# Skewed reads of the position scores: issued unit by unit from POOL's queue instead of SP's

## The chip, the cores and the metric

The kernel runs on 8 cores of one Trainium2 chip. Each core takes 8 of the 64 batch entries; no data passes between cores. The metric is the device time of the slowest core, in microseconds (us).

## What is computed

A layer norm, a cross attention with relative position scores (16 heads of 8, 64 queries and 64 keys per batch entry), a residual, a second layer norm, and a feed-forward part in which each token uses one of 8 experts, with another residual:

```
qh, kh, vh = heads(layernorm(x) @ w_q), heads(ctx @ w_k), heads(ctx @ w_v)
ph = heads(pe @ w_p)
ac = einsum('bhtd,bhsd->bhts', qh + b_u, kh)
bd = left_shift(einsum('bhtd,hmd->bhtm', qh + b_v, ph))
attn = softmax(where(mask, (ac + bd) / sqrt(8), -inf))
x = x + (einsum('bhts,bhsd->bthd', attn, vh).reshape(...) @ w_o)
idx = argmax(layernorm(x) @ Wg + bg)
x = x + expert_idx(layernorm(x))        # gelu(x @ W1[e] + b1[e]) @ W2[e] + b2[e]
```

`left_shift` moves row i of the position scores by i places: what is read for query i starts one column further along than for query i - 1, so that a row-major copy read with a row step one shorter than the rows gives the shifted scores.

## The kernel before, in words

A core's 512 tokens make four tiles of 128 rows (two batch entries each), and each tile two halves of 8 heads: 8 units, u = 0 to 7. Of each unit:

- PE multiplies the position scores G (L557), DVE masks them from PSUM into `g_sb` (`gm`, L421).
- The masked scores go to DRAM with one extra zero column (`shifted_rows`, L230) and come back with rows that are one element shorter (`bd`, L239), once for each of the two batch entries of the tile (64 partitions each). This round trip makes the skew.
- PE multiplies the content scores S and adds the mask (L570, L575), DVE adds `bd` to S (`add`, L435) and takes the row maximum (`max`, L439), POOL subtracts the maximum (`sub`, L316), ACT takes the exponential (`exp`, L365), PE transposes the four blocks (`T`, L586), ACT copies them (`pT`, L368). Per tile, PE multiplies by the values (`PV`), DVE divides, PE projects, DVE adds the residual.
- Then the second norm, the gate and the experts (`U`, L653, and `Y`, L670) of each tile.

Every engine runs a list that was written out by hand (`PE_ORDER`, `DVE_ORDER`, `ACT_ORDER`, `POOL_ORDER`) in that order and waits in that order on semaphores. What matters here of these lists: on PE the transposes of unit 0 stand between S of units 2 and 3, T of unit 1 between S of units 4 and 5; S of unit u waits for addition u - 2, as two PSUM banks take turns. On DVE the masking of units 6 and 7 stands behind addition 0 and its maximum, and additions 2 and 3 stand ahead of their two maxima. On POOL, ahead of the subtractions, stand two powers for the first norm, the mask, and the splits of the expert biases (`bias`, to L310).

SP's queue loads all inputs but one, then carries the round trip, in this order: store of unit 0, store of 1, reads of 0, store of 2 and 3 in one, reads of 1, store of 4 and 5, reads of 2 and 3, store of 6 and 7, reads of 4 and 5, reads of 6 and 7. Each store waits for `gm`, each read for the landing of its own store (`g_out`), and SP issues nothing else while it waits. Addition u waits for the two reads of its unit or pair (`bd`, 32). The results leave on SP at the end.

Of the kernel before, what the change touches and what calls it, by code (L numbers as in the profile page):

```python
# [1 line left out]

# [11 lines left out]
B, T, D = 64, 64, 128  # L32
# [3 lines left out]
NT = NB * T // 128  # L36
# [45 lines left out]
    ("ohbe", 5), ("ohbe", 6), ("ohe", 2), ("ohbe", 7), ("gelu", 2), ("ohe", 3), ("gelu", 3),  # L82
]
POOL_ORDER = [
    ("root1", 0), ("root1", 1), ("mask", 0), ("bias", 0), ("sub", 0), ("sub", 1), ("sub", 2), ("sub", 3),
    ("sub", 4), ("sub", 5), ("root2", 0), ("sub", 6), ("sub", 7), ("root2", 1), ("mU", 1), ("root2", 2), ("mU", 3),
    ("root2", 3), ("mY", 1), ("mY", 3), ("mU", 5), ("mU", 7), ("mY", 5), ("mY", 7),
]
# [6 lines left out]
def xattn_moe_kernel(nc, x, kin, wts, cst, mask, b12_in, late, w1_in, w2_in, out):  # L95
# [5 lines left out]
    with ctx:  # L101
# [112 lines left out]
        @block.sync  # L214
        def _(sp):
            sp.dma_start(x_in[:, 0:2, :], x_t[:, 0:2, :]).then_inc(S["x_in0"], 16)
            sp.dma_start(cs[:], cst).then_inc(S["cst"], 16)
            sp.dma_start(x_in[:, 2:4, :], x_t[:, 2:4, :]).then_inc(S["x_in1"], 16)
            sp.dma_start(k_in[:], kin).then_inc(S["k_in"], 16)
            sp.dma_start(mask_u[:], mask).then_inc(S["mask_in"], 16)  # L220
            for dst, src, done in ((lt[:], late, "late"), (w1[:], w1_in, "w1_in"), (b12[:], b12_in, "b12_in"),
                                   (w2[:], w2_in, "w2_in")):
                sp.dma_start(dst, src).then_inc(S[done], 16)

            def g_store(units):

                first, last = units[0], units[-1] + 1
                sp.wait_ge(S["gm"], last)
                sp.wait_ge(S["zero_g"], 1)
                sp.dma_start(g_dram[first:last].rearrange("u p c -> p u c"), g_sb[:, first:last, :])\  # L230
                  .then_inc(S[f"g_out{first}"], 16)

            def g_shift(units):

                first, last = units[0], units[-1] + 1
                sp.wait_ge(S[f"g_out{first}"], 16)
                halves = g_dram[first:last].rearrange("u (bp i) c -> bp u (i c)", bp=2)[:, :, T - 1:T - 1 + T * (GROW - 1)]
                for bp in range(2):
                    sp.dma_start(bd[64 * bp:64 * bp + 64, first:last, :],  # L239
                                 halves[bp].rearrange("u (i c) -> i u c", c=GROW - 1)).then_inc(S[f"bd{first}"], 16)  # L240

            g_store([0])
            g_store([1])
            g_shift([0])
            g_store([2, 3])
            g_shift([1])
            for n in range(2, NT):
                g_store([2 * n, 2 * n + 1])
                g_shift([2 * n - 2, 2 * n - 1])
            g_shift([NU - 2, NU - 1])  # L250
            for n in range(NT):
                sp.wait_ge(S["y"], n + 1)
                sp.dma_start(o_t[n], y[:, n, :]).then_inc(S["out"], 16)
            sp.wait_ge(S["out"], 16 * NT)
# [14 lines left out]

        @block.gpsimd  # L270
        def _(pool):
            pool.memset(warm[:], 0.0).then_inc(S["warm"], 1)  # L272
            for blk in (qv, qu):
                pool.memset(blk[:], 0.0).then_inc(S["zero_q"], 1)
# [4 lines left out]
            for what, n in POOL_ORDER:  # L279
# [16 lines left out]
                elif what == "bias":  # L296
# [12 lines left out]
                    pool.wait_ge(S["b_parts"], 2)  # L309
                    pool.tensor_copy(b_parts[0:32, :], part_hi[0:32, :]).then_inc(S["b_parts"], 1)  # L310
                    pool.wait_ge(S["b_parts"], 3)
                elif what == "sub":
                    u = n
                    pool.wait_ge(S["top_s"], u + 1)
# [70 lines left out]
        def _(dve):  # L385
            dve.memset(val[:], 0.0).then_inc(S["zero_val"], 1)

            for what, n in DVE_ORDER:
# [42 lines left out]
                    dve.tensor_tensor(any_key[:, 2:3], any_key[:, 0:1], any_key[:, 1:2], ALU.mult).then_inc(S["any"], 1)  # L431
                elif what == "add":
                    dve.wait_ge(S["S_ps"], u + 1)
                    dve.wait_ge(S[f"bd{u if u < 2 else u // 2 * 2}"], 32)
                    dve.tensor_tensor(sc[:, u, :, :].rearrange("p h j -> p (h j)"), score_ps[u % 2],  # L435
                                      bd[:, u, :], ALU.add).then_inc(S["sum_s"], 1)
                elif what == "max":
# [297 lines left out]
```

## Time and profile before

| | us |
|---|---|
| median of 3 runs (slowest core) | 85.47 |
| lowest and highest of them | 84.58, 87.33 |
| profiled execution, span of the slowest core (core 0), first to last instruction | 81.0 |
| profiled execution, spans of the eight cores | 76.8 to 81.0 |
| busy on core 0: PE, DVE, POOL, ACT | 62.4, 47.4, 30.7, 29.9 |

The runs are timed without a profile; the profiled execution is one more, and of it the spans of the cores are given, which leave out what lies around the program's own instructions. Every duration in the rows below comes from this one execution, and from core 0 where no other is named. An engine's busy time is no measure of what bounds the kernel; which wait ends last is.

### The profile page before, as it was taken

Reading aid. Unit: us, or ns where it says so; the run is one execution under the profiler, and the core shown is the slowest. Engines: PE = TensorE matmul, PEld = TensorE weight load, DVE = VectorE, ACT = ScalarE, POOL = GpSimd, SP = SyncE. Lnnn points to the kernel's source line nnn. Section 1 sums busy time; section 2 is a strip of 40 time slices with the busy share of each in tenths; the row PEclk is TensorE's granted clock in tenths of the full one; section 3 lists DMA queues with packets and bytes.
Section 4 is the critical chain, followed back from the end, with each engine's and each line's share of the span. In section 5 each row is a group of like instructions: output and inputs, shape, how many; then the busy total and the mean of one; then the engine's idle time right before and its main releaser. Section 6 shows DMA issues by size and latency. Waiting matters only on the chain.

```text
span 81.0 us, 1509 instructions; the slowest of 8 cores (76.8 to 81.0 us)
## 1 busy us (share of the span) xinstructions
PE 62.4 (77%) x538; PEld 40.3 (50%) x538; DVE 47.4 (59%) x112; ACT 29.9 (37%) x67; POOL 30.7 (38%) x44
## 2 busy tenths in 40 slices
PE   5961999999993437500999999498689699799980
PEld 2311984454331012000262558277489588799970
DVE  3635652798606615004825899989997999433320
ACT  4300171999930320300016361858139242322100
POOL 7503688100000503100455055170626976058910
PEclk9999999999999995555556999999999999999999
DMA  0799920340799943699836000000000000010011
GB/s 9 202 277 224 306 95 0 130 130 12 231 169 169 44 164 75 143 295 82 182 88 177 0 0 8 0 0 0 8 0 0 0 0 12 0 55 10 0 32 32
DMA packets 4535, 6.81 MB, mean 84 GB/s; under 512 B 592, under 2 KB 1968, under 8 KB 4528
## 3 DMA queue, kind: packets, MB, share of 16 engines
q1 hardware_dynamic: 4384, 6.45, 35.4%
q10 hardware_dynamic: 144, 0.27, 1.3%
q8 instruction: 4, 0.07, 0.4%
q14 instruction: 3, 0.02, 0.1%
HBM read 4.35 MB, written 2.36 MB: 83 GB/s over the span
## 4 chain that ended last, share of the span: by engine, by line
PE 41%; DMA 21%; DVE 18%; issue 9%; POOL 7%; SPq 1%; ACT 0%; POOLq 0%; DVEq 0%
DMA shifted_rows<-g_sb 12%; PE ps L653 9%; DMA bd<-shifted_rows 9%; PE ps L557 7%; PE ps L670 6%; PE ps L570 5%; DVE rden L442 3%; DVE key L473 3%; POOL sc L316 3%; DVE hm L267 2%; PE ps L514 2%; PE ps L548 2%; DVE xn L462 2%; DVE top_s L439 2%; DVE x2m L267 2%
## 5 line engine op out<-in xcount | busy, mean ns | idle before, releaser
L316 POOL TENSOR_TENSOR sc<-sc,top_s 128x512 f32<-128x512 f32 x8 | 8.3, 1041 | 29.6 <-DVE top_s L439 29.6
L570 PE MATMUL ps<-kblk,qu 128*128 128x512 f32 x16 | 11.3, 793 | 8.2 <-DVE sc L435 8.2
L435 DVE TENSOR_TENSOR sc<-ps,bd 128x512 f32<-128x512 f32 x8 | 5.4, 689 | 14.7 <-DMA bd<-shifted_rows 13.9
L368 ACT ACTIVATE probT<-ps 128x512 f32<-128x512 f32 x8 | 4.8, 596 | 15.1 <-PE ps L586 15.1
L557 PE MATMUL ps<-pblk,qv 128*128 128x512 f32 x16 | 8.7, 661 | 0.0
L670 PE MATMUL ps<-w,hm 128*128 128x128 f32 x64 | 8.3, 280 | 0.1
L570 PEld LDWEIGHTS ps<-kblk,qu 128*128 128x128 f32 x16 | 3.1, 237 | 10.3 <-issue 9.6
L267 POOL TENSOR_TENSOR x2m<-x2T,chosen 128x512 f32<-128x512 f32 x4 | 5.1, 1268 | 8.3 <-ACT chosen L378 8.3
L653 PE MATMUL ps<-x2m,w 128*128 128x128 f32 x64 | 8.2, 279 | 0.0
L365 ACT ACTIVATE sc<-sc 128x512 f32<-128x512 f32 x8 | 4.9, 626 | 7.8 <-POOL sc L316 7.7
L670 PEld LDWEIGHTS ps<-w,hm 128*128 128x128 f32 x64 | 7.6, 192 | 0.3 <-issue 0.2
L653 PEld LDWEIGHTS ps<-x2m,w 128*128 128x128 f32 x64 | 7.5, 192 | 0.0
L378 ACT ACTIVATE chosen<-ps 128x512 f32<-128x512 f32 x8 | 4.8, 598 | 6.9 <-PE ps L640 6.7
L421 DVE TENSOR_TENSOR g_sb<-ps,cs 128x512 f32<-128x512 f32 x8 | 5.4, 689 | 3.1 <-PE ps L557 3.0
L267 POOL TENSOR_TENSOR hm<-hT,chosen 128x512 f32<-128x512 f32 x4 | 6.6, 1642 | 0.6 <-ACT hT L382 0.6
L339 ACT ACTIVATE kblk<-ps,cs 128x256 f32<-128x256 f32 x16 | 6.3, 480 | 0.1
L586 PE MATMUL ps<-cs,sc 128*128 128x128 f32 x32 | 5.4, 301 | 1.1 <-ACT sc L365 1.1
L267 DVE TENSOR_TENSOR hm<-hT,chosen 128x512 f32<-128x512 f32 x4 | 3.7, 954 | 3.1 <-ACT hT L382 3.1
L439 DVE TENSOR_REDUCE top_s<-sc 128x8 f32<-128x512 f32 x8 | 5.4, 680 | 0.1
L508 PE MATMUL ps<-warm 128*128 128x512 bf16 x10 | 4.4, 631 | 1.0 <-POOL warm L272 1.0
L575 PEld LDWEIGHTS ps<-mask_neg,query_of 64*128 64x128 bf16 x8 | 0.8, 95 | 8.3 <-issue 8.3
L586 PEld LDWEIGHTS ps<-cs,sc 128*128 128x128 f32 x32 | 3.7, 153 | 2.2 <-ACT sc L365 1.3
(87 smaller groups left out, 98.7 us busy)
## 6 DMA issues: line engine op xcount, KB each, us to landing
shifted_rows<-g_sb SPq DMA_DIRECT2D x3, 513.0 KB, 9.6
bd<-shifted_rows SPq DMA_DIRECT2D x6, 256.0 KB, 5.5
w<-in_w SPq DMA_DIRECT2D x2, 512.0 KB, 6.8
shifted_rows<-g_sb SPq DMA_DIRECT2D x2, 256.5 KB, 4.6
bd<-shifted_rows SPq DMA_DIRECT2D x4, 128.0 KB, 7.2
k_in<-in_kin SPq DMA_DIRECT2D x1, 320.0 KB, 5.7
wt<-in_wts ACTq DMA_DIRECT2D x1, 262.0 KB, 4.4
x_in<-in_x SPq DMA_DIRECT2D x2, 128.0 KB, 4.6
```

Of the source, the lines that this page charges most:

```text
L267: eng.tensor_tensor(dst[:, n, four, :], src[:, n, :].unsqueeze(1).broadcast_to([128, 4, 128]), chosen[:, n, four, :], ALU.mult).then_inc(d ...
L316: pool.tensor_tensor(sc[:, u, :, :], sc[:, u, :, :], top_s[:, u, :].unsqueeze(2).broadcast_to([128, HU, T]), ALU.subtract)\
L339: act.activation(kblk[:, :, 2 * half:2 * half + 2, v, :], k_ps[half], ACT.Copy, scale=head_of[:, v:v + 1]).then_inc(S["kblk"], 1)
L365: act.activation(sc[:, u, :, :], sc[:, u, :, :], ACT.Exp, scale=SCALE).then_inc(S["prob"], 1)
L421: dve.tensor_tensor(g_sb[:, u, 0:W].rearrange("p (h c) -> p h c", h=HU), turn_ps[u % 2].rearrange("p (h c) -> p h c", h=HU), reach.unsquee ...
L435: dve.tensor_tensor(sc[:, u, :, :].rearrange("p h j -> p (h j)"), score_ps[u % 2], bd[:, u, :], ALU.add).then_inc(S["sum_s"], 1)
L439: dve.tensor_reduce(top_s[:, u, :], sc[:, u, :, :], AX, ALU.max).then_inc(S["top_s"], 1)
L557: pe.matmul(turn_ps[u % 2], qv[:, hh, t, :, :].rearrange("p b i -> p (b i)"), pblk[:, hh, :, :].rearrange("p h c -> p (h c)"), start=True, ...
L570: pe.matmul(score_ps[u % 2], qu[:, hh, t, :, :].rearrange("p b i -> p (b i)"), kblk[:, hh, t, :, :].rearrange("p h j -> p (h j)"), start=T ...
L586: last = pe.transpose(turn_ps[u % 2][:, 128 * q:128 * q + 128], flat[:, 128 * q:128 * q + 128], ident)
L653: last = pe.matmul(hid_ps[t % 2], w1[:, e * D:(e + 1) * D], x2m[:, t, e, :], start=(e == 0), stop=False)
L670: last = pe.matmul(y_ps[t % 2], hm[:, t, e, :], w2[:, e * D:(e + 1) * D], start=(e == 0), stop=False)
```

## The change

SP's queue now stores each unit by itself, as soon as it is masked, and issues no reads. POOL's queue issues the reads, each unit by itself: units 0 to 3 ahead of the first subtraction, units 4 to 7 each ahead of subtractions 1 to 4. Each read still waits for the landing of its own store, now one for every unit, and each addition for the two reads of its own unit. 5 stores become 8, 10 reads become 16, the bytes are the same.

```diff
 POOL_ORDER = [
-    ("root1", 0), ("root1", 1), ("mask", 0), ("bias", 0), ("sub", 0), ("sub", 1), ("sub", 2), ("sub", 3),
+    ("root1", 0), ("root1", 1), ("mask", 0), ("bias", 0), ("shift", 0), ("shift", 1), ("shift", 2), ("shift", 3),
+    ("sub", 0), ("shift", 4), ("sub", 1), ("shift", 5), ("sub", 2), ("shift", 6), ("sub", 3), ("shift", 7),
     ("sub", 4), ("sub", 5), ("root2", 0), ("sub", 6), ("sub", 7), ("root2", 1), ("mU", 1), ("root2", 2), ("mU", 3),
...
         def _(sp):
...
-            g_store([0])
-            g_store([1])
-            g_shift([0])
-            g_store([2, 3])
-            g_shift([1])
-            for n in range(2, NT):
-                g_store([2 * n, 2 * n + 1])
-                g_shift([2 * n - 2, 2 * n - 1])
-            g_shift([NU - 2, NU - 1])
+            for u in range(NU):
+                g_store([u])
...
         def _(pool):
+            def g_shift(u):
+
+                pool.wait_ge(S[f"g_out{u}"], 16)
+                halves = g_dram[u].rearrange("(bp i) c -> bp (i c)", bp=2)[:, T - 1:T - 1 + T * (GROW - 1)]
+                for bp in range(2):
+                    pool.dma_start(bd[64 * bp:64 * bp + 64, u, :],
+                                   halves[bp].rearrange("(i c) -> i c", c=GROW - 1)).then_inc(S[f"bd{u}"], 16)
...
+                elif what == "shift":
+                    g_shift(n)
...
                 elif what == "add":
                     dve.wait_ge(S["S_ps"], u + 1)
-                    dve.wait_ge(S[f"bd{u if u < 2 else u // 2 * 2}"], 32)
+                    dve.wait_ge(S[f"bd{u}"], 32)
```

## Rows read from the trace of the kernel before

**Rows 1.** The cores: span and mean granted clock of two of the eight.
```profile
core 0: 81.0 us, clock 0.916
...
core 6: 76.9 us, clock 0.933
```

**Rows 2.** The chain that ended last, core 0: start us, us, what.
```profile
20.12 9.57 DMA shifted_rows<-g_sb
...
30.37 7.20 DMA bd<-shifted_rows
...
37.66 0.70 DVE sc L435
...
38.50 2.04 PE ps L570 x2
40.55 0.54 PE ps L575
41.08 1.04 PE ps L586 x4
```

**Rows 3.** The page: clock by slices of 2.03 us; groups (busy, mean ns | idle before, releaser).
```profile
PEclk9999999999999995555556999999999999999999
...
L435 DVE TENSOR_TENSOR sc<-ps,bd 128x512 f32<-128x512 f32 x8 | 5.4, 689 | 14.7 <-DMA bd<-shifted_rows 13.9
...
L365 ACT ACTIVATE sc<-sc 128x512 f32<-128x512 f32 x8 | 4.9, 626 | 7.8 <-POOL sc L316 7.7
```

**Rows 4.** DVE in order of time, core 0: start us, us, instruction.
```profile
16.89 0.69 DVE L421 TENSOR_TENSOR g_sb<-ps,cs 128x512 f32<-128x512 f32 x1
...
18.02 0.68 DVE L421 TENSOR_TENSOR g_sb<-ps,cs 128x512 f32<-128x512 f32 x1
...
26.36 1.28 DVE L421 TENSOR_TENSOR g_sb<-ps,cs 128x512 f32<-128x512 f32 x2
...
49.32 0.69 DVE L435 TENSOR_TENSOR sc<-ps,bd 128x512 f32<-128x512 f32 x1
```

**Rows 5.** DVE in order of time, core 6: additions 2 and 3, addition 7.
```profile
30.10 1.29 DVE L435 TENSOR_TENSOR sc<-ps,bd 128x512 f32<-128x512 f32 x2 [5.61 <-DMA bd<-shifted_rows]
...
44.00 0.69 DVE L435 TENSOR_TENSOR sc<-ps,bd 128x512 f32<-128x512 f32 x1
```

**Rows 6.** SP's queue in order of time, core 0: start us, us, issues.
```profile
18.70 1.32 SPq L239 DMA_DIRECT2D bd<-shifted_rows  x2
20.12 0.53 SPq L230 DMA_DIRECT2D shifted_rows<-g_sb  x1
...
31.07 0.54 SPq L230 DMA_DIRECT2D shifted_rows<-g_sb  x1
```

**Rows 7.** The page's DMA issues: count, KB each, median us to landing.
```profile
shifted_rows<-g_sb SPq DMA_DIRECT2D x3, 513.0 KB, 9.6
...
shifted_rows<-g_sb SPq DMA_DIRECT2D x2, 256.5 KB, 4.6
```

**Rows 8.** POOL in order of time, core 0: start us, us, instruction [idle before].
```profile
14.10 0.39 POOL L310 COPY b_parts<-part_hi 32x256 bf16<-32x256 bf16 x1
26.57 1.04 POOL L316 TENSOR_TENSOR sc<-sc,top_s 128x512 f32<-128x512 f32 x1 [12.09 <-DVE top_s L439]
...
75.42 1.78 POOL L267 TENSOR_TENSOR hm<-hT,chosen 128x512 f32<-128x512 f32 x1 [0.18 <-ACT hT L382]
```

**Rows 9.** Tile bd on SP's queue, 40.3 to 41.5 us: last pair's two reads.
```profile
DMA to landing us min/median/max: 3.6/3.8/4.0
```

**Rows 10.** PE in order of time, core 0: T of unit 3, T of units 4, 5.
```profile
46.93 0.66 PE L586 MATMUL ps<-cs,sc 128*128 128x128 f32 x4
...
49.94 1.09 PE L586 MATMUL ps<-cs,sc 128*128 128x128 f32 x8
```

**Rows 11.** Windows of core 0: busy by engine, granted clock, DMA share, GB/s.
```profile
20.00:30.00 10.00, 6.67 (x18) 2.35 (x17) 3.97 (x8) 4.22 (x10) 1.04 (x1) 1.00 0.99 155
30.00:38.00 8.00, 2.58 (x3) 0.60 (x3) 1.72 (x3) 0.63 (x1) 1.04 (x1) 0.52 0.73 150
```

More of the change, by code:

```diff
@@ L231, in g_store @@
                   .then_inc(S[f"g_out{first}"], 16)
[L233 to L240, printed above, removed]
-            g_store([0])
-            g_store([1])
-            g_shift([0])
-            g_store([2, 3])
-            g_shift([1])
-            for n in range(2, NT):
-                g_store([2 * n, 2 * n + 1])
-                g_shift([2 * n - 2, 2 * n - 1])
-            g_shift([NU - 2, NU - 1])
+            for u in range(NU):
+                g_store([u])
             for n in range(NT):
```

## The prediction, made before the changed kernel was run

> **What bounds the kernel now.** I read the cores first [rows 1]. Core 0 has the longest span, 81.0 us; core 6 runs the same program in 76.9 us. The median of the runs is 85.47 us, 4.5 us above the profiled span of core 0, and I carry these 4.5 us over unchanged. Two per cent of the time is 1.7 us, about what a measurement of this kernel can tell from no change.
>
> Second comes the chain of waits [rows 2]. The reader is to see two transfers in series: the store of units 2 and 3 to DRAM takes 9.57 us from its issue, the skewed read of the same units 7.20 us from the issue of its second half, and only then DVE adds unit 2 (37.66 us) and PE can begin S of unit 4 (38.50 us). The page says the same from the other side [rows 3]: the eight additions (L435) cost 5.4 us and stood 13.9 us waiting for these reads, and TensorE's granted clock reads half (1.2 of 2.4 GHz) in the slices from about 30 to 43 us, while PE starves.
>
> Third, what follows the reads. The last addition (unit 7) begins at 49.32 us on core 0 and ends at 50.01; the program ends 31.0 us later [rows 1, 4]. Core 6 added units 2 and 3 at 30.10 us, 7.56 us earlier than core 0, ended its last addition at 44.69 us, 5.3 us earlier, and the whole span is 4.1 us shorter [rows 1, 5]. So an earlier read of units 2 and 3 pays about half of what it gains.
>
> Fourth, why the transfers are late: SP's queue [rows 6]. SP issues in order and waits in order. Unit 3 is masked at 18.70 us (18.02 + 0.68), but the store of units 2 and 3 leaves at 20.12, behind 1.32 us of issuing the two reads of unit 0. Units 6 and 7 are masked at 27.64 us and stored from 31.07, because SP stood waiting for the store of units 2 and 3 to land, at 29.7, and then issued their reads [rows 2, 4, 6].
>
> **The change part by part.**
>
> *Stores alone on SP, one unit each.* SP now waits for the masking and nothing else. Unit 2 can leave at 17.6 us (16.89 + 0.69) and unit 3 at 18.7, instead of 20.12 together [rows 4, 6]. Eight issues instead of five cost SP three more of 0.53 us, off the path, since nothing else is queued there until the results. For the landing the rows give two ends: 4.6 us for a store of one unit, 9.6 us for a pair [rows 7]. Units 2 to 5 leave one after another, like a pair but each with a semaphore of its own; I take the middle, 7.1 us. Unit 2 has then landed at 24.7, unit 3 at 25.8 us.
>
> *Reads on POOL.* POOL ends its bias splits at 14.49 us and then idles 12.09 us until the first subtraction, which takes 1.04 us [rows 8]; in this hole lie the first four pairs of reads. Each of the 16 read issues occupies POOL. The trace has no DMA issued by POOL, so I bound it: 0.66 us is what SP pays for an issue of such a read (1.32 for two [rows 6]), 1.78 us is POOL's longest instruction [rows 8]. Below nothing is excluded, since an issue has to pass through POOL's order. I take 1.04 us, POOL's own instruction on a tile of this size, which is about as many times the lower end as the upper end is of it. For its landing I take from 4.0 us (the last pair, with nothing beside it [rows 9]) to 7.2 us (beside a store [rows 2]). The Trainium skill (DMA: Bandwidth & Descriptors, Specifications) puts the first byte of a DMA issued from GpSimd at about 1 us against 0.6 us from SP; by that the last landing would come an estimated 0.4 us later, and the forecast would be 82.4 instead of 82.0 us. No row shows it.
>
> *The new order on POOL.* The wait for the store of unit 3 and its two issues now stand ahead of subtraction 0, and behind that subtraction are exp, T of unit 0, and in PE's order S of units 3 and 4. Reads of unit 0: 18.70 to 20.78 us (the store of unit 0 lands at 18.70, when SP issues its reads now [rows 6]). Unit 1: to 22.86. Unit 2 waits for its landing: 24.7 to 26.8. Unit 3: to 28.9. Subtraction 0 ends at 29.9, instead of 27.61 now. Exp takes 0.63 [rows 3], T 1.04 and S 2.04 + 0.54 at the clock of the starved stretch [rows 2]: T of unit 0 ends at 31.6, S of unit 3 at 34.2. S of unit 4 starts there instead of at 38.50: 4.3 us earlier. It needs addition 2: the second read of unit 2 is issued at 25.8, lands 29.8 to 33.0, and is added by 33.7. So that hides.
>
> *What is late next.* Reads of unit 4: 29.9 to 32.0 (the store, ready at about 20 us, has landed even after 9.6); subtraction 1 to 33.0; reads of unit 5 to 35.1. Subtraction 2 waits for the maximum of unit 2, which DVE takes after addition 3: 34.2 + 0.7 + 0.7 = 35.6; it ends at 36.6. Reads of unit 6: 36.6 to 38.7; the masking of units 6 and 7 stands behind addition 0, so it slips by the 0.76 us that POOL's two issues take longer than SP's, to 28.4 us, and with 7.1 to 9.6 us the stores have landed at 35.5 to 38.0: within 1.4 us of POOL's arrival. Subtraction 3 to 39.7, reads of unit 7 to 41.8. The last issue starts at 40.8 and lands 4.0 us later, at 44.8; addition 7 is due at 49.32 - 4.3 = 45.0. Subtractions 3, 4 and 5 end at 39.7, 42.8 and 43.9; T of unit 3 and T of units 4 and 5, which need them, are due at 46.93 - 4.3 = 42.6 and 49.94 - 4.3 = 45.6 [rows 10]. With 0.63 for exp all three fit, by 1.1 us at the narrowest; without this cover each us that POOL is late would show in full.
>
> *The sum.* 81.0 - 4.3 = 76.7 us if the reads land in 4.0 us. With 7.2 us the last one comes at 48.0, 3.0 us late, and 1.3 us remain. Core 6 points between: of 7.56 us it kept 4.1, which makes 2.3 us of 4.3. I take 3.5 us, nearer to the sum, since the last reads, as now, have no store beside them. 81.0 - 3.5 = 77.5 us span, and 85.47 - 3.5 = 82.0 us.
>
> **The rivals.**
>
> *The DMA engines are the bound.* Between 20 and 30 us the core's 16 engines are 0.99 busy at 155 GB/s [rows 11]. If they are full, the same bytes land as late as now, whoever issues them, and the gain is only what SP held back: 20.12 - 18.70 = 1.4 us, so 84.1 us. The Trainium skill (DMA: Bandwidth & Descriptors, Issuing engines are not separate DMA queues) speaks for this: queues of several engines share the same 16 DMA engines, and only issue time is saved. Against it: the engines' share is 0.73 from 30 to 38 us [rows 11], when the read on the chain was still under way, so the bytes were waiting on order, not on engines alone.
>
> *POOL becomes the bound, slower than before.* In POOL's order 16 issues and four subtractions stand ahead of the last landing. Without any other wait the last issue starts at 18.70 + 15 P + 4 x 1.04 us, where P is one issue; with 4.0 for landing and 0.69 for the addition the last addition ends at 27.55 + 15 P. That passes today's 50.01 at P = 1.50 us, and 2% at P = 1.61. At P = 1.65 it is 2.3 us late: 87.8 us; at the upper bound, 1.78, it is 4.2 us: 89.7. For it: POOL's own 1.78 us instruction on a tile of this size [rows 8], and 16 in a row make a small error large. Against it: SP's 0.66 for the same issue.
>
> *The change doesn't do what it says* would need POOL busy when the stores land; the 12.09 us hole excludes that for units 0 to 3.
>
> **How the numbers follow.** Forecast, reads earlier at P near 1.04: 0.50, with its own range of 80.0 to 83.7 us. Better than that: 0.06; with P = 0.66 and stores landing in 4.6 us subtraction 0 is no later than now (27.6), S of unit 4 starts at 31.9, 6.6 us earlier, which gives 78.9. DMA engines as the bound, 84.1 us: 0.20. POOL as the bound: 0.22, of which 0.05 within 2% and 0.17 beyond. The last 0.02 are other ways of becoming slower. Faster by over 2%: 0.56; within: 0.25; slower: 0.19. The range goes from 78.7 to 87.9 us: it takes in the low bounds of the unknown costs and the POOL rival up to P = 1.65.
>
> **What would show it.** Right: 16 DMA instructions on POOL of about 1.0 us; SP's stores of units 2 and 3 issued by 19 us and landed by 26; S of unit 4 starting near 34 us; the last addition ending near 46.5, and 31 us from there to the end. The DMA rival: POOL's issues early, landings not. The POOL rival: POOL busy without a gap from 19 us to beyond 46, and DVE's additions waiting for reads that were issued late. What would make the prediction wrong: issues far from 1.04 us; stores that land later because four of them and the reads are under way together on all eight cores; and the clock: I left the half-speed stretch as it is, and if PE starves less it moves or shrinks, for a gain of its own, up to half of 3.6 us (2.04 + 0.54 + 1.04) for each S and T pair that then runs at full speed.

## The result, and the profile after

The changed kernel is slower, where faster was forecast: 89.59 us (median of 4 runs, 87.47 to 93.51) against 86.39 us for the kernel before (4 runs, 84.58 to 87.33). The ratio is 1.0327, with a 95% interval of [1.0227, 1.0426]. The forecast was 82.0 us. In some runs of any kernel the cores of one die take longer at a lower clock: ratios leave such runs out, and where one is missing further down, too few others were left, and medians and ranges of all runs stand instead.

The cores after (answers to [rows 1]). All eight spans lie between 81.6 and 85.7 us; before it was 76.8 to 81.0. I read core 3, the slowest.

```profile
core 2: 81.6 us, clock 0.874
core 3: 85.7 us, clock 0.880
...
core 6: 85.5 us, clock 0.840
```

The page after: the clock by slices of 2.14 us, two groups of instructions (busy, mean ns of one | idle time before them, what ended it), and the two kinds of transfers of the round trip (count, KB each, median us from issue to landing). It answers to [rows 3, 7].

```profile
PEclk9999569999999855555599999965999999999999
...
L412 DVE TENSOR_TENSOR sc<-ps,bd 128x512 f32<-128x512 f32 x8 | 5.5, 686 | 19.5 <-DMA bd<-shifted_rows 18.1
L244 POOL DMA_DIRECT2D bd<-shifted_rows x16 | 8.6, 539 | 14.4 <-DMA shifted_rows<-g_sb 14.4
...
shifted_rows<-g_sb SPq DMA_DIRECT2D x8, 256.5 KB, 9.3
bd<-shifted_rows POOLq DMA_DIRECT2D x16, 128.0 KB, 5.7
```

The additions (now L412) stood 18.1 us waiting for the reads, 13.9 before. An issue on POOL cost 0.54 us, so POOL was not the reason: POOL itself waited 14.4 us for stores to land. And a store of one unit took 9.3 us to land, about what a store of two units took before (9.6 [rows 7]). That figure alone does not say what a store costs, since up to six of them are under way at once here; its landing may hold what it waited for the others.

The chain of waits after (start us, us, what), which answers to [rows 2]:

```profile
13.84 5.16 DMA shifted_rows<-g_sb
...
19.57 0.76 POOL bd L244
20.33 17.63 DMA bd<-shifted_rows
38.05 0.70 DVE sc L412
...
39.55 1.04 POOL sc L293
40.59 0.48 POOL bd L244
41.07 5.36 DMA bd<-shifted_rows
...
46.95 0.70 DVE sc L412
```

Before, the long wait was for units 2 and 3. Now it is for the very first read, of unit 0: 17.63 us for 128 KB. The read at 41.07 is that of unit 4. Its store was issued at 19.55 and had landed 13.7 us later, but in POOL's new order the read stands behind subtraction 0. SP's queue and POOL in order of time show why it stands there (these answer to [rows 6, 8]; the number in brackets is idle time before the instruction and what ended it).

```profile
13.84 27.17 SPq L213 DMA_DIRECT2D shifted_rows<-g_sb  x8
```

```profile
19.57 1.30 POOL L244 DMA_DIRECT2D bd<-shifted_rows  x2 [4.25 <-DMA shifted_rows<-g_sb]
23.08 1.03 POOL L244 DMA_DIRECT2D bd<-shifted_rows  x2 [2.22 <-DMA shifted_rows<-g_sb]
27.98 1.03 POOL L244 DMA_DIRECT2D bd<-shifted_rows  x2 [3.86 <-DMA shifted_rows<-g_sb]
33.06 1.03 POOL L244 DMA_DIRECT2D bd<-shifted_rows  x2 [4.06 <-DMA shifted_rows<-g_sb]
39.55 1.04 POOL L293 TENSOR_TENSOR sc<-sc,top_s 128x512 f32<-128x512 f32 x1 [5.46 <-DVE top_s L416]
```

The four pairs of reads lie in POOL's hole, as the change intended, but each waits for its store, and these land at 19, 23, 28 and 33 us. Landing times by tile, core 3: first the store of unit 2 (issued at 17.04), then that of unit 3 (18.16).

```profile
DMA to landing us min/median/max: 10.7/10.7/10.7
...
DMA to landing us min/median/max: 14.6/14.6/14.6
```

And the two reads of unit 0 on POOL's queue:

```profile
DMA to landing us min/median/max: 13.8/15.7/17.6
```

DVE (answers to [rows 4]) and PE in order of time, core 3:

```profile
38.05 0.69 DVE L412 TENSOR_TENSOR sc<-ps,bd 128x512 f32<-128x512 f32 x1 [17.03 <-DMA bd<-shifted_rows]
...
39.38 1.28 DVE L398 TENSOR_TENSOR g_sb<-ps,cs 128x512 f32<-128x512 f32 x2
...
52.73 0.69 DVE L412 TENSOR_TENSOR sc<-ps,bd 128x512 f32<-128x512 f32 x1
```

```profile
38.89 2.04 PE L547 MATMUL ps<-kblk,qu 128*128 128x512 f32 x2 [14.86 <-DVE sc L412]
...
43.87 1.12 PE L547 MATMUL ps<-kblk,qu 128*128 128x512 f32 x2
```

Addition 0 starts at 38.05 (on the other cores between 28.3 and 35.7; before, at 25.03 on core 0), and the masking of units 6 and 7, which stands behind it, moves from 26.36 [rows 4] to 39.38, so that a second round of store and read begins at 40 us. PE is idle for 14.86 us ahead of S of unit 2, and S of unit 4 starts at 43.87 instead of 38.50 [rows 2]. That the last addition ends only 3.4 us later (at 53.4, before at 50.0 [rows 4]) is because from 38 us on the reads of units 1 to 3 are there too and the units follow each other closely: 15.4 us from the first addition to the end of the last.

Windows of core 3 (busy by engine and count, granted clock, DMA share, GB/s), against [rows 11]:

```profile
14.00:48.00 34.00, 19.14 (x127) 8.37 (x126) 13.68 (x28) 11.24 (x27) 12.27 (x21) 0.80 0.79 112
...
30.00:38.00 8.00, 0.00 (x0) 0.00 (x0) 0.00 (x0) 0.00 (x0) 1.03 (x2) 0.50 0.86 112
```

From 30 to 38 us only POOL does anything, TensorE's clock is granted at half (1.2 GHz), and the DMA engines are 0.86 busy at 112 GB/s; before they were 0.73 busy at 150. They were kept busier and moved less. Over 14 to 48 us the share lay between 0.51 and 0.63 on the eight cores before, and lies between 0.75 and 0.88 after, for the same bytes of round trip.

### The profile page after: what moved, and what is told of

Same layout as the page of the kernel before. It is cut to its first block, busy times and chain, and to the rows that moved or that the text cites. A ratio compares the mean times of both kernels' runs of the same rounds, so it can differ in the third digit from the quotient of the medians.

```text
span 85.7 us, 1522 instructions; the slowest of 8 cores (81.6 to 85.7 us)
## 1 busy us (share of the span) xinstructions
PE 60.8 (71%) x538; PEld 40.7 (47%) x538; DVE 47.3 (55%) x112; ACT 30.1 (35%) x67; POOL 39.2 (46%) x60
## 2 busy tenths in 40 slices
DMA packets 4167, 6.81 MB, mean 79 GB/s; under 512 B 736, under 2 KB 2112, under 8 KB 4160
## 4 chain that ended last, share of the span: by engine, by line
DMA 33%; PE 29%; DVE 17%; issue 10%; POOL 8%; ACT 1%; POOLq 0%; DVEq 0%
DMA bd<-shifted_rows 27%; PE ps L630 9%; DMA shifted_rows<-g_sb 6%; PE ps L647 5%; DVE key L450 3%; DVE sc L412 2%; POOL sc L293 2%; PE ps L617 2%; DVE hm L234 2%; DVE rden L419 2%; PE ps L491 2%; PE ps L563 2%; DVE top_s L416 2%; POOL bd L244 1%; PE ps L534 1%
## 5 line engine op out<-in xcount | busy, mean ns | idle before, releaser
L547 PE MATMUL ps<-kblk,qu 128*128 128x512 f32 x16 | 9.7, 688 | 14.9 <-DVE sc L412 14.9
L412 DVE TENSOR_TENSOR sc<-ps,bd 128x512 f32<-128x512 f32 x8 | 5.5, 686 | 19.5 <-DMA bd<-shifted_rows 18.1
L244 POOL DMA_DIRECT2D bd<-shifted_rows x16 | 8.6, 539 | 14.4 <-DMA shifted_rows<-g_sb 14.4
L563 PE MATMUL ps<-cs,sc 128*128 128x128 f32 x32 | 5.9, 319 | 0.0
## 6 DMA issues: line engine op xcount, KB each, us to landing
shifted_rows<-g_sb SPq DMA_DIRECT2D x8, 256.5 KB, 9.3
```

Source lines behind the costliest of these rows:

```text
L244: pool.dma_start(bd[64 * bp:64 * bp + 64, u, :], halves[bp].rearrange("(i c) -> i c", c=GROW - 1)).then_inc(S[f"bd{u}"], 16)
L547: pe.matmul(score_ps[u % 2], qu[:, hh, t, :, :].rearrange("p b i -> p (b i)"), kblk[:, hh, t, :, :].rearrange("p h j -> p (h j)"), start=T ...
L563: last = pe.transpose(turn_ps[u % 2][:, 128 * q:128 * q + 128], flat[:, 128 * q:128 * q + 128], ident)
```

## The experiments

Five groups, in the order in which they were run. Each group had its own runs of the kernel before: medians 83.88 us (7 runs, 83.12 to 85.49), 86.44 (13, 85.61 to 88.69), 84.01 (11, 81.60 to 84.60), 83.65 (17, 82.62 to 85.06) and 83.44 us (11, 82.02 to 85.57). Diffs marked "of after" start from the changed kernel, those "of before" from the kernel before; where the units of a store or a read are regrouped, the semaphores that are waited on follow and are not shown.

### First group: too many stores at once, POOL's queue, or the masking behind addition 0?

**Pace the stores as before** (of after):

```diff
             for u in range(NU):
+                if u in (2, 4, 6):
+                    sp.wait_ge(S[f"g_out{ {2: 0, 4: 1, 6: 3}[u] }"], 16)
                 g_store([u])
```

> Changed kernel, but SP waits for the landing of store 0 ahead of store 2, of store 1 ahead of store 4, of store 3 ahead of store 6, about as the kernel before did; reads stay on POOL, unit by unit. Theory A (a burst of four stores in flight holds back the landing of the reads of unit 0): these reads land by 27 us, the masking of units 6 and 7 ends before 30 us, the last read lands by 46 us, and the time is within 2% of the kernel before. Theory B (reads issued by POOL move slowly by themselves): the reads of unit 0 still land after 30 us and the ratio stays at 1.02 or more. Theory C (256 KB pieces cost more than 512 KB ones): ratio 1.02 or more, with the reads of unit 0 early and the later ones late.

Measured: 86.42 us, ratio 1.0387 [1.0281, 1.0493]. The loss stays; a store still took 10.7 us to land at the median. Stores that leave too early, one behind the other, are not the cause.

**Reads on ACT's queue** (of after; the reads in ACT's order, each pair ahead of the exponentials as they stood ahead of POOL's subtractions):

```diff
 ACT_ORDER = [
...
+    ("kblk", 3), ("val", 0), ("kblk", 4), ("kblk", 5), ("kblk", 6), ("kblk", 7), ("shift", 0), ("shift", 1), ("shift", 2),
+    ("shift", 3), ("exp", 0), ("shift", 4), ("pT", 0), ("exp", 1),
...
-                    pool.dma_start(bd[64 * bp:64 * bp + 64, u, :],
...
+                    act.dma_start(bd[64 * bp:64 * bp + 64, u, :],
```

> Changed kernel, with the same reads issued by ACT's queue instead of POOL's, units 0 to 3 after its last copy of the keys and units 4 to 7 each ahead of a later exponential; the burst of stores on SP stays. Theory A: the reads of unit 0 land after 29 us all the same, and the ratio is 1.02 to 1.06. Theory B: they land by 26 us and the kernel is no slower than before. Theory C: as A in time.

Measured: 86.92 us, ratio 1.0327 [1.0199, 1.0456], the changed kernel's own ratio. The loss is there whether POOL or ACT issues the reads.

**Mask units 6 and 7 ahead of addition 0** (of after):

```diff
-    ("qu", 0), ("qu", 1), ("gm", 2), ("any", 0), ("gm", 3), ("qu", 2), ("gm", 4), ("gm", 5), ("qu", 3), ("add", 0),
-    ("max", 0), ("gm", 6), ("gm", 7), ("add", 1), ("max", 1), ("add", 2), ("add", 3), ("max", 2), ("max", 3),
+    ("qu", 0), ("qu", 1), ("gm", 2), ("any", 0), ("gm", 3), ("qu", 2), ("gm", 4), ("gm", 5), ("qu", 3), ("gm", 6),
+    ("gm", 7), ("add", 0), ("max", 0), ("add", 1), ("max", 1), ("add", 2), ("add", 3), ("max", 2), ("max", 3),
```

> Changed kernel, with the masking of units 6 and 7 ahead of addition 0 in DVE's list, so that all eight stores leave by 23.5 us. Theory A: the reads of unit 0 land later still, at 36 to 42 us, but the second round of stores behind them is gone; the last read lands at 43 to 46 us instead of 51, and the ratio to the kernel before is 0.97 to 1.01. Theory B: reads trickle after the stores as now, the last lands at 48 us or later, ratio 1.01 to 1.03. Theory C: as B.

Measured: 93.03 us (91.34 to 94.91), slower than before (83.88) and than the other three of this group. A miss: the second round of store and read disappears, and the stores, now all eight in one stretch, take 15.5 us to land instead of 9.3, at a DMA share of 0.92 over 14 to 48 us. The late masking is a consequence of the late reads, not what costs the time.

**SP's order of before, but stores and reads unit by unit** (of before):

```diff
             g_store([0])
             g_store([1])
             g_shift([0])
-            g_store([2, 3])
+            g_store([2])
+            g_store([3])
             g_shift([1])
...
```

> Kernel before, with stores and reads unit by unit, all on SP's queue in the order of before (two stores, then the reads of an earlier pair). Theory A: no burst beyond two stores, so within 2% of the kernel before. Theory B: the same, since nothing is on POOL. Theory C: slower by 2% or more, with reads that land later than in the kernel before.

Measured: 86.75 us, ratio 1.0299 [1.0125, 1.0473]. Nothing is issued by POOL here and SP waits as it did before, and the loss is there all the same. So it comes with the splitting, of the stores or of the reads or of both.

### Second group: pairs again, and the number of transfers

**The change with units paired as before** (of after):

```diff
-    ("root1", 0), ("root1", 1), ("mask", 0), ("bias", 0), ("shift", 0), ("shift", 1), ("shift", 2), ("shift", 3),
-    ("sub", 0), ("shift", 4), ("sub", 1), ("shift", 5), ("sub", 2), ("shift", 6), ("sub", 3), ("shift", 7),
+    ("root1", 0), ("root1", 1), ("mask", 0), ("bias", 0), ("shift", 0), ("shift", 1), ("shift", 2),
+    ("sub", 0), ("sub", 1), ("shift", 4), ("sub", 2), ("sub", 3), ("shift", 6),
...
-            for u in range(NU):
-                g_store([u])
+            for units in ([0], [1], [2, 3], [4, 5], [6, 7]):
+                g_store(units)
...
```

> Changed kernel, with the stores and the reads grouped again as in the kernel before (units 0, 1, then pairs): 15 transfers instead of 24, still all stores as early as they can leave on SP and all reads on POOL. Theory D (each transfer's completion stalls all 16 DMA engines while earlier stores are in flight, so the count of transfers is what costs): DMA engines busy 17 to 22 us between 14 and 48 us, as in the kernel before, instead of 25 to 30, and a ratio of 0.97 to 1.01. Theory A (the burst of stores): busy 24 us or more, reads of unit 0 landing after 29 us, ratio 1.02 or more.

Measured: 87.35 us, ratio 1.0017 [0.9931, 1.0102]. With pairs the loss is gone.

**The same, with SP waiting as before**, so that only the queue of the reads differs from the kernel before (of the kernel just above):

```diff
+                if units[0] > 1:
+                    sp.wait_ge(S[f"g_out{ {2: 0, 4: 1, 6: 2}[units[0]] }"], 16)
                 g_store(units)
```

> As the kernel with pairs on POOL, and SP's stores held back as in the kernel before: units 2 and 3 wait for the landing of store 0, 4 and 5 for store 1, 6 and 7 for store 2 and 3. So the only thing that differs from the kernel before is the queue that issues the reads. Theory D and theory A both: within 1.5% of the kernel before. Theory B (reads from POOL's queue are slower by themselves): ratio 1.02 or more, with reads that land later behind the same stores.

Measured: 87.18 us (86.52 to 89.45), against 86.44 (85.61 to 88.69). The ranges overlap almost wholly: no difference can be told.

**Nine tiny transfers more** (of before; on ACT's queue, 64 bytes each, during the round trip):

```diff
+                if what == "tick":
+                    for k in range(3 * n, 3 * n + 3):
+                        act.dma_start(tick[:, k:k + 1], cs[0:16, 0:1]).then_inc(S["tick"], 16)
```

> Kernel before, with nine added transfers of 64 bytes from SBUF to SBUF, issued by ACT in three groups of three where ACT is idle (after the key copies, after the copy of T of unit 0, after the exponential of unit 1), each with its own 16 increments: 24 transfers instead of 15, the bytes and the order of the rest unchanged. Theory D: DMA engines busy 24 us or more between 14 and 48 us, ratio 1.02 to 1.04. Theory A, and any theory of bytes or queues: within 1% of the kernel before.

Measured: 88.50 us (85.66 to 89.30) against 86.44 (85.61 to 88.69): inconclusive, since the ranges overlap.

**Fewer transfers** (of before; units 6 and 7 are also masked ahead of addition 0, as above; that part of the edit is not shown):

```diff
             g_shift([1])
-            for n in range(2, NT):
-                g_store([2 * n, 2 * n + 1])
-                g_shift([2 * n - 2, 2 * n - 1])
-            g_shift([NU - 2, NU - 1])
+            g_store([4, 5, 6, 7])
+            g_shift([2, 3])
+            g_shift([4, 5, 6, 7])
```

> Kernel before, with the masking of units 6 and 7 ahead of addition 0, the stores of units 4 to 7 in one transfer, and their reads in two: 12 transfers instead of 15. Theory D: fewer stalls, DMA engines busy at most 18 us between 14 and 48 us, and a ratio of 0.96 to 1.00. Theory A: a store of 1 MB is a burst as well; additions 4 and 5 wait for all of it, ratio 1.01 to 1.04.

Measured: 91.08 us (89.68 to 92.17), slower. A miss for the theory that the number of transfers costs the time, but not a clean one: the store of four units (1,026 KB) took 17.8 us to land, and the reads of units 2 and 3, queued behind it, 12.0. With the masking first, as in the first group, all the stores are under way when the early reads want to come back.

### Third group: which split, and the number of transfers again

**Only the reads by unit** (of before):

```diff
-            for n in range(2, NT):
-                g_store([2 * n, 2 * n + 1])
-                g_shift([2 * n - 2, 2 * n - 1])
-            g_shift([NU - 2, NU - 1])
+            g_store([4, 5])
+            g_shift([2])
+            g_shift([3])
+            g_store([6, 7])
+            for u in range(4, NU):
+                g_shift([u])
```

> Kernel before, all on SP, stores in pairs as before, reads unit by unit (5 stores, 16 reads instead of 10). Theory D (count of transfers, whichever they are): about two thirds of the loss of the kernel with both by unit, ratio 1.015 to 1.025. Theory E (it is the single stores that cost): 1.00, within 1%. Theory F (it is the single reads): 1.02 to 1.04.

Measured: 82.33 us (81.25 to 83.67) against 84.01 (81.60 to 84.60): no loss.

**Only the stores by unit** (of before):

```diff
-            g_store([2, 3])
+            g_store([2])
+            g_store([3])
             g_shift([1])
-            for n in range(2, NT):
-                g_store([2 * n, 2 * n + 1])
-                g_shift([2 * n - 2, 2 * n - 1])
-            g_shift([NU - 2, NU - 1])
+            g_store([4])
+            g_store([5])
+            g_shift([2, 3])
+            g_store([6])
+            g_store([7])
+            g_shift([4, 5])
+            g_shift([6, 7])
```

> Kernel before, all on SP, stores unit by unit, reads in pairs as before (8 stores instead of 5, 10 reads). Theory D: about one third of the loss, ratio 1.005 to 1.015. Theory E: 1.02 to 1.04, with the DMA engines busy 25 us or more between 14 and 48 us. Theory F: 1.00, within 1%.

Measured: 87.36 us (86.32 to 89.86) against 84.01 (81.60 to 84.60). The ranges do not touch. This is the loss. The page's transfers, first with the reads split, then with the stores split:

```profile
bd<-shifted_rows SPq DMA_DIRECT2D x16, 128.0 KB, 3.7
shifted_rows<-g_sb SPq DMA_DIRECT2D x3, 513.0 KB, 9.4
```

```profile
shifted_rows<-g_sb SPq DMA_DIRECT2D x8, 256.5 KB, 10.1
```

Half the bytes in a store, and it lands no earlier. Part of that may be waiting beside its neighbour; what a row costs by itself stands in the table below the fifth group.

**Twenty-four tiny transfers** (of before: the nine above, made 12, 4 and 8 at the three places):

```diff
+                    for k in range(*((0, 12), (12, 16), (16, 24))[n]):
```

> Kernel before, with 24 added transfers of 64 bytes, SBUF to SBUF, issued by ACT in its idle time (12 after the key copies, 4 after the copy of T of unit 0, 8 after the exponential of unit 1): 39 transfers instead of 15, the same bytes and order otherwise. Theory D: ratio 1.05 or more, DMA engines busy 26 us or more between 14 and 48 us. If the count by itself costs nothing: within 1.5% of the kernel before.

Measured: 83.77 us (82.90 to 84.45) against 84.01 (81.60 to 84.60). The ranges overlap, and the 5% or more that the theory of the number asked for is excluded, though the change adds only nine transfers; a cost of one or two per cent is not. With the reads by unit, which make 21 transfers instead of 15 without a loss, the number as the cause is out.

**All pairs**, units 0 and 1 too (of before):

```diff
-            g_store([0])
-            g_store([1])
-            g_shift([0])
+            g_store([0, 1])
             g_store([2, 3])
-            g_shift([1])
...
+            g_shift([0, 1])
...
```

> Kernel before, with units 0 and 1 in a pair as well: 4 stores and 8 reads, 12 transfers, SP in the same alternating order. Theory D: fewer stalls, ratio 0.97 to 1.00; additions 0 and 1 come some 2 us later than addition 0 now, which the chain through units 2 and 3 hides. Theory A (stores in flight together): 1.01 or more, since the store of 0 and 1 runs into that of 2 and 3.

Measured: 83.94 us (81.48 to 85.04) against 84.01 (81.60 to 84.60): no difference can be told.

### Fourth group: what about a store of one unit is slow?

Two things distinguish it from a store of a pair: its size, and the order of its rows. A pair is written row by row with the two units alternating, 128 rows apart in DRAM; one unit is written in rows of 513 elements (2,052 bytes) that follow each other without a gap.

**The same size and count, but rows of two units alternating** (of before: each pair of units in two stores, of 64 partitions each):

```diff
-                sp.dma_start(g_dram[first:last].rearrange("u p c -> p u c"), g_sb[:, first:last, :])\
-                  .then_inc(S[f"g_out{first}"], 16)
+                for r in ((slice(0, 128),) if first < 2 else (slice(0, 64), slice(64, 128))):
+                    sp.dma_start(g_dram[first:last, r].rearrange("u p c -> p u c"), g_sb[r, first:last, :])\
+                      .then_inc(S[f"g_out{first}"], 16)
```

> Kernel before, with each store of a pair cut in two by partitions (rows 0 to 63 of both units, rows 64 to 127 of both units): 8 stores of 256.5 KB each, as many and as large as with stores by unit, but rows of two units alternate in each. Theories H and I: as the kernel before, ratio 0.98 to 1.01. Theory J: ratio 1.02 to 1.05.

Measured: 81.90 us, ratio 0.9820 [0.9753, 0.9886]. Eight stores of 256.5 KB each, as after, and no loss in the times. So neither the size nor the count of the stores by itself is the cause. What is left is how a store's rows lie: neighbours, or rows of two units in turn (each of these stores also takes 64 partitions instead of 128). The trace can't confirm it: the profiled execution was the slowest of the six (85.85 us; the others 81.27 to 83.86), and in it these stores took as long to land as those of single units.

```profile
shifted_rows<-g_sb SPq DMA_DIRECT2D x8, 256.5 KB, 9.8
```

**The change without its split of the stores** (of after; POOL reads by unit, as early as the pair has landed):

```diff
-            for u in range(NU):
-                g_store([u])
+            for units in ([0], [1], [2, 3], [4, 5], [6, 7]):
+                g_store(units)
```

> The changed kernel with its stores in pairs again (units 0, 1, then pairs), reads unit by unit on POOL as changed. Theories H, I and J alike: the single stores were the loss, so ratio 0.96 to 1.00. If the move to POOL or the burst of early stores costs something of its own: 1.01 or more.

Measured: 84.16 us (12 runs), ratio 0.9998 [0.9937, 1.0060]. One edit undone, and the whole loss of the change is gone. No gain is left either. On the slowest core a pair of units now takes 12.8 us to land (9.6 before [rows 7]), the reads 3.9.

```profile
bd<-shifted_rows POOLq DMA_DIRECT2D x16, 128.0 KB, 3.9
shifted_rows<-g_sb SPq DMA_DIRECT2D x3, 513.0 KB, 12.8
```

**Stores by unit, with rows of 2,112 bytes** (of the kernel with only the stores by unit; the 15 further columns are zero, and the read takes the first 512 of 527):

```diff
-GROW = W + 1
+GROW = W + 16
...
-                                 halves[bp].rearrange("u (i c) -> i u c", c=GROW - 1)).then_inc(S[f"bd{first}"], 16)
+                                 halves[bp].rearrange("u (i c) -> i u c", c=GROW - 1)[:, :, 0:W]).then_inc(S[f"bd{first}"], 16)
```

> The kernel with stores by unit and reads in pairs, all on SP, with rows of 528 instead of 513 elements in SBUF and in DRAM (2112 bytes, a multiple of 64, 3% more bytes stored), so that no two rows share 64 bytes. Theory H (rows that follow each other on one DMA engine meet in the same 64 bytes and wait for each other; in a pair a row of the other unit lies between): stores no slower than in pairs, mean store packet 110 to 160 ns, ratio to the kernel before 0.97 to 1.01. Theory I (256 KB in one place of DRAM is slower than two places) and theory J (more and smaller stores cost by themselves): ratio 1.02 to 1.05, mean store packet 155 ns or more, as with 513.

Measured: 74.28 us, ratio 0.8900 [0.8834, 0.8967], a gain that none of the theories had. A store of one unit, 3% larger, lands in half the time, with its 256 KB in one place of DRAM as before, so theory I is out at this row length:

```profile
shifted_rows<-g_sb SPq DMA_DIRECT2D x8, 264.0 KB, 5.0
```

**The changed kernel with rows of 2,112 bytes** (of after, the same two lines, `[:, 0:W]` in POOL's read):

> The changed kernel with rows of 528 instead of 513 elements and nothing else. Theory H: the loss goes, ratio to the kernel before 0.95 to 1.00, reads of unit 0 landing by 28 us. Theories I and J: still 1.02 to 1.04, reads of unit 0 after 28 us.

Measured: 71.27 us (70.24 to 72.96), ratio 0.8555 [0.8497, 0.8612]. This beats both kernels, and by more than theory H's 0.95. Its page (slowest core, span 68.5 us):

```profile
PEclk9999856999999999999999999999999999999999
...
L244 POOL DMA_DIRECT2D bd<-shifted_rows x16 | 8.6, 541 | 5.5 <-DMA shifted_rows<-g_sb 5.5
...
L412 DVE TENSOR_TENSOR sc<-ps,bd 128x512 f32<-128x512 f32 x8 | 5.5, 687 | 4.2 <-DMA bd<-shifted_rows 4.0
...
shifted_rows<-g_sb SPq DMA_DIRECT2D x8, 264.0 KB, 5.1
bd<-shifted_rows POOLq DMA_DIRECT2D x16, 128.0 KB, 3.9
```

The additions wait 4.0 us instead of 18.1, and the clock is full from about 12 us on. Its last addition, in order of time on DVE:

```profile
36.75 0.69 DVE L412 TENSOR_TENSOR sc<-ps,bd 128x512 f32<-128x512 f32 x1
```

It ends at 37.4 us, 31.1 us before the end of the span.

### Fifth group: shares

**The kernel before with rows of 2,112 bytes** (the same two lines; pairs, SP's order):

> The kernel before with rows of 528 elements and nothing else. Theory H: most of the gain comes with the rows, ratio 0.86 to 0.92; what the queue change is worth with rows that do not meet is the difference to the changed kernel with 528 (0.8555), and the prediction's schedule (reads not behind stores on SP) says that difference is a gain of about 3.5 us, so 0.89 to 0.91. If the change is worth nothing even then: 0.85 to 0.865.

Measured: 74.25 us, ratio 0.8913 [0.8830, 0.8995].

```profile
shifted_rows<-g_sb SPq DMA_DIRECT2D x3, 528.0 KB, 5.7
...
shifted_rows<-g_sb SPq DMA_DIRECT2D x2, 264.0 KB, 2.1
```

Pairs (0.8913) and single units (0.8900, above) now cost the same: at this row length the split is free. And the change, 0.8555 against 0.8913, is worth 3.6 points of the time before, some 3.0 us of 83.44.

**Rows of 2,112 bytes that start 4 bytes off** (of the changed kernel with these rows):

```diff
-    g_dram = nc.dram_tensor("shifted_rows", (NU, 128, GROW), F32, kind="Internal").ap()
+    g_flat = nc.dram_tensor("shifted_rows", (NU * 128 * GROW + 16,), F32, kind="Internal").ap()
+    g_dram = g_flat[1:1 + NU * 128 * GROW].rearrange("(u p c) -> u p c", u=NU, p=128)
```

> The changed kernel with rows of 528 elements, but the scratch in DRAM begins 4 bytes into a line of 64: same pitch, same bytes as the kernel with 528, and again each row ends in the 64 bytes in which the next begins. Theory H: the gain of 528 goes, ratio to the kernel before 1.00 or more. Theory K (it is the pitch of 2112 bytes, which spreads rows otherwise over DRAM, not the ends of the rows): 0.84 to 0.88, as with 528.

Measured: 75.18 us, ratio 0.8911 [0.8814, 0.9008], between what the two theories asked for.

```profile
shifted_rows<-g_sb SPq DMA_DIRECT2D x8, 264.0 KB, 7.4
```

Counted from the start of the scratch, the end of each row and the start of the next lie in the same 64 bytes again, as they do nearly everywhere with rows of 2,052 bytes, and no row starts at a multiple of 64; the run does not tell these two apart. Together they cost 3.6 points (0.8555 to 0.8911) and take the stores from 5.1 to 7.4 us. From there to 1.0327 with rows of 2,052 bytes it is another 14 points, which this run leaves with the row's length or pitch.

The DMA share over 14 to 48 us, lowest and highest of the eight cores of each profile, sets the kernels side by side. The round trip has the same bytes in each, or 3% more in the stores with long rows. Beside it stands the mean time of a stored row: every row is one DMA packet of 2,052 or 2,112 bytes in the trace, 1,024 of them on each core, and the mean is over all eight cores.

| kernel | DMA share | stored row, ns | ratio or median |
|---|---|---|---|
| before | 0.51 to 0.63 | 133 | 1 |
| only reads by unit | 0.53 to 0.62 | 135 | 82.33 of 84.01 us |
| change without the split of the stores | 0.54 to 0.73 | 139 | 0.9998 |
| eight stores, rows of two units alternating (slowest execution) | 0.56 to 0.71 | 170 | 0.9820 |
| only stores by unit | 0.66 to 0.78 | 184 | 87.36 of 84.01 us |
| SP's order, both by unit | 0.73 to 0.88 | 215 | 1.0299 |
| the change | 0.75 to 0.88 | 206 | 1.0327 |
| before, rows of 2,112 bytes | 0.40 to 0.45 | 91 | 0.8913 |
| the change, rows of 2,112 bytes, 4 bytes off | 0.43 to 0.54 | 115 | 0.8911 |
| the change, rows of 2,112 bytes | 0.37 to 0.46 | 90 | 0.8555 |

This is the clearest sign of the cost. The change and the change without the split of its stores issue the same rows at nearly the same times, and a row takes 206 ns in one and 139 in the other. Not every row is slower: the median is 85 or 86 ns in all ten kernels. What grows is the share of rows that take more than 300 ns: 7% both before and without the split, 15% with the change, 0.15% or less with long rows, and 4% when these start 4 bytes off.

## Why the prediction was wrong, point by point

The failed term was the landing of a store by itself. The two ends that the sum took for it were medians of three stores and of two, and the kernel before already had a slower one. This is its store of units 4 and 5, issued at 22.17 us on core 0, two us behind that of units 2 and 3:

```profile
DMA to landing us min/median/max: 12.0/12.0/12.0
```

- **What bounds the kernel**: held. The round trip through DRAM led the chain before and after, and with faster stores the time fell to 71.27 us.
- **When the stores leave**: held. Units 2 and 3 were issued at 17.04 and 18.16 us; 17.6 and 18.7 were forecast.
- **The landing of a store by itself, "the middle, 7.1 us" between 4.6 and 9.6**: this is the step that failed. On core 3 units 2 and 3 took 10.7 and 14.6 us, beyond the upper end, and landed at 27.7 and 32.8 instead of 24.7 and 25.8. The middle assumed that a unit lands earlier than a pair because it has half the bytes. But in stores of one unit a row costs more: 206 ns on average against 139 in the same kernel with pairs. Splitting the stores alone loses (87.36 of 84.01 us); undoing that split alone removes the loss (0.9998). It does not bring the forecast gain: with pairs, too, stores that leave early took 12.8 us at the median on the slowest core. So the term was too small for either kind of store, and the split made a loss of it.
- **The landing of a read, 4.0 to 7.2 us**: failed for unit 0. Its upper end was too low even for the kernel before, where a read of unit 1 took 8.8 us on core 0; here the second read of unit 0 took 17.6 us on core 3. On six of the eight cores the last read of unit 0 landed 0.2 to 0.8 us after a store that was under way beside it (on core 3 at 37.96, the store of unit 5 at 37.70); on cores 1 and 6 it landed at 28.4 and 28.2, just before the store of unit 3 (28.5 and 29.4). The Trainium skill (DMA: Bandwidth & Descriptors, Queues, rings and completion order) has a rule that bears on this: the write that signals a transfer's end is strongly ordered and lands only after every earlier write of the same DMA engine. The six cores agree with it, and the other two don't contradict it, since a store lands over several us on its 16 engines; no run here tests it by itself. So on core 3 "the masking of units 6 and 7 slips by 0.76 us" became 13.0 us (26.36 to 39.38).
- **S of unit 4 at 34.2, last addition near 46.5**: 43.87 and 53.4. Both follow from the two steps above.
- **31 us from the last addition to the end**: held nearly: 32.3 us (85.7 - 53.4) on core 3, 30.7 to 32.2 on the others, 31.1 us in the fastest version.
- **POOL becomes the bound**: refuted. An issue cost 0.54 us, under the lower bound of 0.66; break-even was 1.50. With pairs stored, a read from POOL landed in 3.9 us at the median and one from SP in 3.7. Of the 0.19 that the forecast gave to a slower kernel, 0.17 stood on this rival: the chance for slower was given for a reason that did not come.
- **The DMA engines are the bound, 84.1 us**: half right, though its 84.1 us was a gain as well. Who issues a transfer indeed matters little (0.9998 with pairs in the stores; 1.0327 on ACT's queue as on POOL's). The Trainium skill's rule that was named beside this rival, that queues of several engines share the same 16 DMA engines, agrees with both. But the rival took the engines' time for the same bytes as given, and it was not: the share over 14 to 48 us rose from 0.51 to 0.63 up to 0.75 to 0.88.
- **"Stores that land later because four of them and the reads are under way together"**, named as what would make it wrong: stores did land later, but with SP pacing them the loss stays (1.0387, 1.0299). Crowding lengthens the transfers (15.5 us for a store with all eight in one stretch, 93.03 us for the whole), yet it is not what turned the change into a loss: stores in pairs that leave nearly as early (0.9998, 1.0017) lose nothing.
- **The schedule itself** gains where stores land early. With 5.1 us a store, the change is worth some 3.0 us. That this is near the 3.5 us of the sum is in part luck: the sum had been worked out for stores of 7.1 us and against a kernel with short rows, whose pairs took 9.6.

What stays open: why rows of 2,052 bytes are slow. The extra time sits in a minority of them, as the shares above 300 ns show. The Trainium skill (DMA: Bandwidth & Descriptors, How a descriptor splits into AXI transactions) says that a descriptor that starts on a 256-byte boundary goes out in 256-byte transactions and a leftover; 2,052 bytes would leave one of 4 bytes, 2,112 one of 64. By that rule and what the section adds for other starts, a row of either length takes an estimated nine transactions wherever it starts in these kernels, if the scratch begins on such a boundary, and one in four of the long rows takes ten when they start 4 bytes off. That agrees with the direction of the run 4 bytes off, whose rows took 115 ns instead of 90, but would make rows of 2,052 and 2,112 bytes cost alike; measured, they cost 133 and 91 ns in the kernel before. In the runs, length and pitch were changed together, and the reads no longer lie end to end with long rows, so the other 14 points are not divided among these. Why rows of two units in turn are cheaper than neighbours isn't shown either, and that it is their order rests on times alone (0.9820 against 87.36 of 84.01 us).

## What to carry to other kernels

Before reordering queues around a slow transfer, ask why it is slow: padding a row by 60 bytes was worth three times what the reordering was (10.9 points of the time before against 3.6). A split of a transfer changes the order in which its rows are written, not only its size, so a landing time for the part can't be interpolated between rows for other shapes. And a small read that is issued among large stores may come in about when they do: up to 17.6 us after its issue from POOL on the slowest core, 15.7 us from ACT.

## What the runs showed of the hardware

- Stores of 256.5 KB in neighbouring rows of 2,052 bytes took 8.5 to 10.7 us to land at the median in five kernels that store by unit, with eight cores storing (15.5 us with all eight stores in one stretch); in rows of 2,112 bytes (264 KB) 5.0 to 5.1 us, and 7.4 us when these rows started 4 bytes off.
- A stored row takes 85 or 86 ns at the median in every kernel of the table; its mean lay between 90 ns (long rows) and 215 ns (neighbouring short rows), through the rows that take more than 300 ns (under 1 in 500 of the former, 1 in 6 of the latter).
- POOL's issue of a transfer of 128 KB cost 0.54 us (16 of them, 8.6 us). SP's ten issues of reads on core 0 before took 0.48 to 0.85 us each, 0.61 at the median.
- Twenty-four transfers of 64 bytes beside the round trip cost nothing that the ranges show (83.77 of 84.01 us).
- A read of 128 KB landed in 4.6 us at the median of all eight cores, and in 10.3 us at most, in the kernel with only the reads by unit; in the changed kernel it took 7.6 us, and 18.2 at most.
